# Handing GpSimd 124 or 127 rows of a tile instead of 96, and SyncE 4 or 1 instead of 32, in a two-layer graph network

## The chip, the core and the metric

The kernel runs on one core of a Trainium2 chip. The metric is the device time of one execution in microseconds (us). A core has five engines, named here as in the profile: PE (TensorE, matrix products; its weight loads are PEld), DVE (VectorE), ACT (ScalarE), POOL (GpSimd) and SP (SyncE, which only waits and issues DMAs). The DMAs of all of them are carried out by 16 DMA engines.

## The reference, cut to what matters

There are 12500 nodes with 64 values each and 400000 edges (src, dst), sorted by dst. Two layers follow each other, each with a residual and a layer norm:

```
edge_index = stack([src, dst])
x = layernorm(x + L0(x, edge_index))
x = layernorm(x + L1(x, edge_index))

L0:  x_i, x_j = x[dst], x[src]
     h = leaky(concat(x_i, x_j - x_i) @ W1 + b1, 0.01)
     h = leaky(h @ W2 + b2, 0.01)
     out = segment_sum(h, dst)

L1:  graph attention, 4 heads, with a loop edge for each node
     xw = x @ W;  logits = leaky(a_src[src] + a_dst[dst], 0.2)
     alpha = softmax of logits over the edges of each dst
     out = mean over heads of segment_sum(xw[src] * alpha, dst) + bias
```

What counts here is `x[src]`: for each of the 400000 edges a row of a node table in HBM has to be fetched by its number, once in each layer.

## The kernel before, in words

**Tiles, groups, super groups.** 128 edges are a tile (one edge per partition), TG = 8 tiles a group, GS = 8 groups a super group of TS = 64 tiles. There are 3125 tiles, so NS = 49 super groups; the last one, number 48, has only REST = 53 tiles. Rows of layer 0 are 384 bytes (`q_dram`, three bf16 parts of 64), rows of layer 1 are 276 bytes (`x_dram`, 69 floats). The buffer `big` has two halves (`half`, 0 for even and 1 for odd super groups), each for one super group.

**Who fetches.** GpSimd (`gathers`) gathers a tile with one indirect DMA, one row for each partition, with the row numbers in `idx`. It does so for all tiles of a super group but one. Tile `LENT[l]` (number 63, the last, in layer 0, and number 0 in layer 1) is lent to SyncE, which fetches its 128 rows one by one (`fetch_rows`), each with a DMA whose source offset it first loads into a register, 32 offsets at a time (`LOAD`), from a row of byte offsets (`place_dram`, brought to `numbers` by `row_numbers`). Of a second tile, `PART[l]` (number 62, the last that GpSimd gathers, in layer 0, and number 1, the first that it gathers, in layer 1), GpSimd gathers the first P - MORE = 96 rows and SyncE fetches the MORE = 32 others. So SyncE has ROWS = 160 rows in each super group. In super group 48 of layer 0 nothing is lent; in layer 1 it is.

**Order on SyncE, layer 0** (`landed`). For each of the 8 groups it first fetches the rows from `ROWCUT[r]` to `ROWCUT[r + 1]`, then waits until the group's gathers have landed (`slot`), then tells PE (`ready`). `ROWCUT` is 0, 32, 64, 96, 96, 128, 160, 160, so there are 32 rows ahead of groups 0, 1, 2, 4 and 5, and none ahead of 3 and 6. Ahead of group 7 it waits until all of its own rows are there. After group 1 it also brings the next super group's `idx`, `dstc` and `numbers`.

**Order on SyncE, layer 1** (`chunk1`). It waits for the super group before the last to have arrived (`gdone`), brings `idx` and `numbers`, waits until the first group of the buffer half is free (`buffer_free`), fetches 160 rows in a row, and then brings `dstc` and the segment flags.

**Order on GpSimd.** `gathers` waits for `idx`, then for each group until PE (layer 0, `z1`) or DVE (layer 1, `y1`) has read what the same place held two super groups ago, and issues its gathers. Nothing else is on its queue in the two layers.

**Who consumes.** In layer 0 PE waits for `ready` of each group. In layer 1 DVE waits in `arrived`, between groups 6 and 7 of a super group, for all gathers and all of SyncE's rows of the next one; its first instruction after that is the copy in L800. A layer has STEPS = 488 steps, one for each pair of group and block of 128 destinations that touch, about ten in a super group.

**Semaphores of SyncE's rows.** The rows of a super group go in turn to two semaphores `rows_here[l][half][0]` and `[1]`, 80 rows to each; the waiters ask for 8 * ROWS = 1280 more each time.

Of the kernel before, what the change touches and what calls it, by code (L numbers as in the profile page):

```python
# [23 lines left out]
N, E, D, H = 12500, 400000, 64, 4  # L24
P = 128
# [4 lines left out]
GS = 8  # L30
TS = TG * GS
# [23 lines left out]
LENT = (TS - 1, 0)  # L55
PART = (TS - 2, 1)
LOAD = 32
MORE = 32
ROWS = P + MORE
ROWB = (2 * BF, 4 * XW)  # L60
FOURS = -(-NB // 4)
# [5 lines left out]
def build(nc, x, src, dst, W1, b1, W2, b2, W, att_src, att_dst, bias, out, q_dram, x_dram, srcT_dram,  # L67
# [3 lines left out]
    ds = bass.ds  # L71
    ctx = ExitStack()
    with ctx:
# [73 lines left out]
        g0r = big[:, 0:TS * BF].bitcast(bf16).rearrange("p (t d) -> p t d", d=BF)  # L147
        g1 = big[:, 0:2 * TS * XW].rearrange("p (t d) -> p t d", d=XW)
# [21 lines left out]
        s = {n: sem("s_" + n) for n in names}  # L170
# [6 lines left out]
        rows_here = [[[sem(f"rows{l}{p}{a}") for a in range(2)] for p in range(2)] for l in range(2)]  # L177
# [60 lines left out]
        sgp, sgv = sem("sg_pe"), sem("sg_dve")  # L238
        places_of = [rowD[64:64 + NS, l * ROWS:(l + 1) * ROWS] for l in range(2)]
        u8 = mybir.dt.uint8  # L240
        tables = [t.bitcast(u8).rearrange("n d -> (n d)").rearrange("(a n) -> a n", a=1) for t in (q_dram, x_dram)]
        meaned = sem("ln_meaned")
        centred, squared, spread, rooted, normed = [sem(f"ln_{n}") for n in "centred squared spread rooted normed".split()]
# [25 lines left out]
        def apart(eng):  # L269

            eng.sem_inc(idle, 1)
# [43 lines left out]
        def _(sp):  # L315
# [23 lines left out]
            sp.dma_start(places_of[1][0:NS - 1, 0:P], whole_supers[:, 0:P]).then_inc(s["place_in"], 16)  # L339
            sp.dma_start(places_of[1][0:NS - 1, P:ROWS], whole_supers[:, 2 * P - MORE:2 * P]).then_inc(s["place_in"], 16)  # L340
            sp.dma_start(places_of[1][NS - 1:NS, 0:P], last_super[:, 0:P]).then_inc(s["place_in"], 16)
# [23 lines left out]
            at = dst.rearrange("(p c) -> p c", p=P)  # L365
# [15 lines left out]
            numbers = [rowD[32:33, k * ROWS:(k + 1) * ROWS] for k in range(2)]  # L381
# [10 lines left out]

            def fetch_rows(l, half, lo, hi):

                for a in range(lo, hi, LOAD):
                    offsets = nc.values_load_multi_w_load_instructions(  # L396
                        numbers[half][:, a:a + LOAD], [mybir.EngineType.SP], min_val=0, max_val=(N - 1) * ROWB[l],
                        skip_runtime_bounds_check_because="a node's number times the bytes of a row")[1]
                    for j, at in enumerate(offsets):
                        if l:  # L400
                            t, p = (LENT[1], a + j) if a < P else (PART[1], P - MORE + a + j - P)
                        else:
                            t, p = (LENT[0], a + j - MORE) if a >= MORE else (PART[0], P - MORE + a + j)
                        o = (g1 if l else g0r)[p:p + 1, half * TS + t, :].bitcast(u8)
                        sp.dma_start(o, tables[l][:, ds(at, ROWB[l])]).then_inc(rows_here[l][half][j % 2], 16)  # L405

            ROWCUT = [min(ROWS, LOAD * -(-ROWS * r // (LOAD * (GS - 1)))) for r in range(GS)]

            def landed(i, q, half, more, lent):

                apart(sp)
                n = TG
                if lent:
                    buffer_free(0, i)
                    sp.wait_ge(row_no[half], q * 16 + 16)
                    apart(sp)
                for r in range(GREST if final(i) else GS):
                    if lent and r < GS - 1:
                        fetch_rows(0, half, ROWCUT[r], ROWCUT[r + 1])
                    if lent and r == GS - 1:  # L420
                        for a in range(2):
                            sp.wait_ge(rows_here[0][half][a], q * (8 * ROWS) + 8 * ROWS)
                        n = TG - 1
                    if final(i):
                        n = min(TG, REST - r * TG)
                    sp.wait_ge(slot[half][r], q * (16 * (TG if r < GS - 1 else TG - 1)) + 16 * n)
                    sp.sem_inc(ready, 1)  # L427
                    if r == 1 and more:
                        chunk(0, i + 1, 1 - half)
                        row_numbers(0, i + 1, 1 - half) if more > 1 else None  # L430
                sp.sem_inc(gdone, 1)
# [56 lines left out]
        @block.gpsimd  # L488
        def _(pool):
            nc.gpsimd.iota(iotaf[:, :], [[1, P]], base=0, channel_multiplier=0,  # L490
                           allow_small_or_imprecise_dtypes=True).then_inc(s["cst"], 1)
            nc.gpsimd.iota(blk[:, :], [[P, NB]], base=0, channel_multiplier=0,
                           allow_small_or_imprecise_dtypes=True).then_inc(s["cst"], 1)
            nc.gpsimd.memset(ident[:, :], 0.0).then_inc(s["idn"], 1)
            pool.wait_ge(s["idn"], 1)
            nc.gpsimd.affine_select(out=ident[:, :], in_=ident[:, :], compare_op=ALU.not_equal, fill=1.0,
                                    base=0, pattern=[[-1, P]], channel_multiplier=1).then_inc(s["idn"], 1)
            for l in range(2):
                if l:
                    for c in range(NCH):  # L500
                        pool.wait_ge(meaned, c + 1)
                        y = x0[:, c * BC:(c + 1) * BC, :]
                        mm = mean[:, c * BC:(c + 1) * BC]
                        nc.gpsimd.tensor_tensor(y, y, mm.unsqueeze(2).to_broadcast([P, BC, D]), ALU.subtract
                                                ).then_inc(centred, 1)
                if l == 0:
                    pool.wait_ge(s["q_out"], 16 * (len(QCUT) - 1))
                    pool.wait_ge(s["bt"], 2)
                    pool.wait_ge(s["t_out"], 32)
                else:  # L510
                    pool.wait_ge(x_out, 16 * NCH)

                def gathers(i, q, half):
                    n = q + 1 + (0 if l == 0 else (NS - NS // 2 if half == 0 else NS // 2))
                    pool.wait_ge(idx_in[half], n * 16)

                    def steps_before(r):
                        gone = pool.value_load(Bt[0:1, ds(i * GS + r, 1)], min_val=0, max_val=NB - 1)  # L518
                        return pool.snap(i * GS + gone + (r + PAST - AHEAD))

                    free = steps_before(0)
                    for r in range(GREST if final(i) else GS):
                        pool.wait_ge(L[l]["y1" if l else "z1"], free)
                        apart(pool)
                        lent = LENT[l] if l or not (isinstance(i, int) and i == NS - 1) else TS
                        for t in range(r * TG, min(r * TG + TG, REST) if final(i) else r * TG + TG):
                            if t == lent:
                                continue
                            n = P - MORE if lent < TS and t == PART[l] else P
                            o = (g1 if l else g0r)[0:n, half * TS + t, :]  # L530
                            nc.gpsimd.indirect_dma_start(  # L531
                                o, None, x_dram if l else q_dram,
                                bass.IndirectOffsetOnAxis(ap=idx[0:n, half, t:t + 1], axis=0)
                            ).then_inc(gath[half] if l else slot[half][r], 16)
                            if t % TG == TG - 1 and r < GS - 1:
                                free = steps_before(r + 1)
                supers(pool, gathers)


        @block.vector  # L540
        def _(dve):
# [64 lines left out]
            for k in range(FOURS + 1):  # L606
                if k < FOURS:
                    n = min(4, NB - k * 4)
# [5 lines left out]
                if k:  # L614
                    n = min(4, NB - (k - 1) * 4)
# [177 lines left out]
            def arrived(i, q, half):  # L793

                dve.wait_ge(gath[half], q * (16 * (TS - 1)) + 16 * ((REST if final(i) else TS) - 1))
                for a in range(2):
                    dve.wait_ge(rows_here[1][half][a], q * (8 * ROWS) + 8 * ROWS)
                dve.sem_inc(gdone, 1)
                gt = g1[:, half * TS:(half + 1) * TS, D + 1:XW].rearrange("p (g j) h -> p j h g", j=TG)
                v.tensor_copy(edgeA[:, :, :].rearrange("p j (h g) -> p j h g", h=H), gt).then_inc(sgv, 1)  # L800
                dve.wait_ge(row_in, i * (16 * H) + 16 * H)
                v.tensor_scalar(rowF[0:GS, :], rowR[0:GS, 1:GE + 1], -1.0, None, ALU.is_lt).then_inc(sgv, 1)
# [621 lines left out]
```

## Time and profile before

| | us |
|---|---|
| median of the two runs | 8119.67 |
| their range | 8113.78 to 8125.56 |
| the profiled execution, its own time | 8100.71 |
| its span, first to last instruction | 8098.9 |
| first gather of layer 0 / last | 95.88 / 3937.81 |
| first gather of layer 1 / last | 4025.47 / 7881.12 |

Time is counted from the first instruction. The profiled execution is one of its own, 19 us under the median; durations below are taken from it. GpSimd's busy time is that of the instructions by which it makes its gathers' descriptors, not the time of the transfers.

### The profile page before, as it was taken

What the parts mean: (1) busy time and instruction counts of PE and PEld (TensorE: products, weight loads), DVE (VectorE), ACT (ScalarE), POOL (GpSimd) and SP (SyncE); (2) the same over time, 40 slices, a digit from 0 to 9 for tenths busy, and PEclk for the clock granted to TensorE, in tenths of its full rate; (3) what the DMA queues carried; (4) which work ended last, traced back from release to release, by engine and by line L of the source; (5) the groups of instructions that cost most, each with busy time, mean ns of one, the idle gap of its engine ahead of it and who ended that gap; (6) DMA issues with size and microseconds to landing.
All of it is one profiled execution on the core that took longest, in us unless ns stands there. A gap on an engine that the chain in (4) does not pass through costs nothing.

```text
span 8098.9 us, 241137 instructions
## 1 busy us (share of the span) xinstructions
PE 5847.1 (72%) x46756; PEld 4483.4 (55%) x46757; DVE 5627.8 (69%) x13489; ACT 3848.8 (48%) x10073; POOL 5836.5 (72%) x6169
## 2 busy tenths in 40 slices
PE   6787787877777777787646666666666667666667
PEld 5555555555555555555435555555555555555556
DVE  5555555555555555555648888888888888888887
ACT  4444444444444444444325445454544545445454
POOL 4777777777777777777577777777777777777770
PEclk8999999999999999999769889898988889889898
DMA  4222222222222222222221111211111111111110
GB/s 112 41 41 41 41 41 41 41 42 41 41 41 41 41 41 41 41 41 41 38 32 31 32 31 32 32 31 32 31 32 31 32 32 31 32 31 32 31 30 17
DMA packets 305347, 305.68 MB, mean 38 GB/s; under 512 B 199001, under 2 KB 203674, under 8 KB 304444
## 3 DMA queue, kind: packets, MB, share of 16 engines
q0 software_dynamic: 196896, 259.28, 18.0%
q1 hardware_dynamic: 105992, 39.88, 2.3%
q10 hardware_dynamic: 2068, 3.20, 0.1%
q14 instruction: 377, 3.09, 0.1%
q8 instruction: 14, 0.23, 0.0%
HBM read 285.52 MB, written 16.36 MB: 37 GB/s over the span
## 4 chain that ended last, share of the span: by engine, by line
POOL 46%; issue 24%; PE 13%; DVE 5%; SPq 5%; POOLq 3%; DVEq 2%; ACT 1%; DMA 1%; ACTq 0%
POOL big L531 46%; PE pu L1141 5%; SPq L405 3%; POOLq L518 3%; PE ps L1023 1%; PE pu L1037 1%; ACT ST L1261 1%; PE pu L1071 1%; PE ps L1060 1%; PE ps L1055 1%; SPq L396 1%; DVE state L870 1%; DVE ps L812 1%; DVE Y L841 1%; DVE rowD L817 0%
## 5 line engine op out<-in xcount | busy, mean ns | idle before, releaser
L531 POOL DMA_INDIRECT big<-q_dram,idx x3077 | 2904.9, 944 | 1031.9 <-issue 1030.4
L531 POOL DMA_INDIRECT big<-x_dram,idx x3076 | 2918.7, 949 | 971.0 <-issue 968.3
L1141 PE MATMUL pu<-Y,S 128*128 128x265 f32 x7856 | 2286.0, 439 | 1076.4 <-DVE state L870 1076.4
L1141 PEld LDWEIGHTS pu<-Y,S 128*128 128x128 f32 x7856 | 1581.6, 212 | 1434.0 <-issue 1156.2
L841 DVE TENSOR_TENSOR Y<-big,ps 128x1040 f32<-128x1040 f32 x982 | 1211.5, 1234 | 364.6 <-PE pu L1141 240.5
L640 DVE TENSOR_TENSOR S<-ps,few 128x1024 f32 x976 | 1194.9, 1224 | 158.3 <-DVE few L635 119.4
L680 DVE TENSOR_TENSOR ps<-ps,rowX 128x512 f32<-128x512 f32 x490 | 342.7, 699 | 1314.1 <-ACT rowX L1272 1314.1
L1261 ACT COPY ST<-ps 128x1024 bf16<-128x1024 bf16 x488 | 493.9, 1012 | 1276.1 <-PE ps L1023 1248.2
L1037 PE MATMUL pu<-rowX,S 128*128 128x192 bf16 x3928 | 549.5, 267 | 444.3 <-SPq L427 390.6
L1344 ACT COPY ST<-ps 128x1024 bf16<-128x1024 bf16 x489 | 494.4, 1011 | 608.4 <-PE ps L1164 569.2
L1037 PEld LDWEIGHTS pu<-rowX,S 128*128 (+1 forms) x3928 | 379.4, 99 | 596.9 <-issue 510.1
L1055 PE MATMUL ps<-big,identb 128*128 x2928 | 523.1, 287 | 255.2 <-ACT ST L1261 253.8
L1335 ACT CAST S<-S 128x512 f32 (+1 forms) x981 | 614.9, 627 | 0.0
L1060 PE MATMUL ps<-state,ST 128*128 x11712 | 607.6, 197 | 0.0
L1023 PE MATMUL ps<-identb,S 128*128 128x128 bf16 x3904 | 551.4, 236 | 60.1 <-issue 17.3
L1288 ACT ACTIVATE Y<-pu 128x512 f32<-128x512 f32 x489 | 292.0, 597 | 613.2 <-PE pu L1071 594.6
L1071 PE MATMUL pu<-edgeE,rowA 128*128 128x128 f32 x3912 | 568.8, 289 | 0.8 <-ACT rowA L1275 0.8
L1060 PEld LDWEIGHTS ps<-state,ST 128*128 128x128 bf16 x11712 | 517.5, 100 | 66.2
L1071 PEld LDWEIGHTS pu<-edgeE,rowA 128*128 128x128 f32 x3912 | 475.6, 192 | 112.7 <-issue 111.6
L1353 ACT ACTIVATE ps<-dw 128x32 f32<-128x32 f32 x490 | 98.5, 201 | 914.5 <-DVE dw L904 910.2
L1023 PEld LDWEIGHTS ps<-identb,S 128*128 x3904 | 377.8, 97 | 252.1 <-issue 146.5
L1055 PEld LDWEIGHTS ps<-big,identb 128*128 128x128 bf16 x2928 | 254.7, 98 | 418.5 <-issue 379.8
(182 smaller groups left out, 8194.9 us busy)
## 6 DMA issues: line engine op xcount, KB each, us to landing
big<-x_dram SPq DMA_DIRECT2D x7840, 0.3 KB
big<-q_dram SPq DMA_DIRECT2D x7680, 0.4 KB
big<-q_dram,idx POOLq DMA_INDIRECT x3077
big<-x_dram,idx POOLq DMA_INDIRECT x3076
rowX<-flag_dram SPq DMA_DIRECT2D x196, 32.0 KB
x_dram<-big SPq DMA_DIRECT2D x7, 483.0 KB, 6.8
idx<-srcT_dram SPq DMA_DIRECT2D x98, 32.0 KB
dstc<-dstT_dram SPq DMA_DIRECT2D x98, 32.0 KB
```

What stands on the lines that cost most here:

```text
L531: nc.gpsimd.indirect_dma_start(o, None, x_dram if l else q_dram, bass.IndirectOffsetOnAxis(ap=idx[0:n, half, t:t + 1], axis=0)).then_inc(g ...
L640: v.tensor_tensor(S[:, ds(buf, TG), :], iotas[k.l][:, :].unsqueeze(1).to_broadcast([P, TG, P]), rel[:, :].unsqueeze(2).to_broadcast([P, TG ...
L841: v.tensor_tensor(Y[:, rows, 0:UW].rearrange("p t (h d) -> p t h d", h=H), g1[:, ds(at + h * 4, 4), 0:D + 1].unsqueeze(2).to_broadcast([P, ...
L1023: last = t_.transpose(o[:, t * P:t * P + P], hot[:, t, :], identb[:, :])
L1037: last = t_.matmul(ps[6][:, 0:BF].rearrange("p (k d) -> p k d", k=3), hot[:, t, :], h2p[:, :, t * D:t * D + D], start=(t == 0), stop=(t == ...
L1055: t_.matmul(ps[4 + h][:, 0:256], identb[:, :], g0[:, ds(k.r * TG + (half * TS + 4 * h), 4), j, :], start=(j == 0), stop=False, skip_group_ ...
L1060: last = t_.matmul(ps[4 + h][:, t * D:t * D + D], ST[:, h * 4 + t, :], pq[:, 0, ds(k.b, 1), j, :], start=False, stop=(t == 3 and j == 2), ...
L1071: last = t_.matmul(ps[7][:, j * P:j * P + P], h1T[:, j, :], w2d[:, :], start=False, stop=(j == 3), skip_group_check=True)
L1141: last = t_.matmul(bank, Sf[:, t, :], Y[:, t, :], start=(t == 0), stop=(t == 7))
L1261: a_.copy(ST[:, :, :], ps[0][:, :].bitcast(bf16).rearrange("p (t n) -> p t n", t=TG)).then_inc(L[k.l]["sts"], 1)
L1335: a_.copy(Sf[:, h * 4:h * 4 + 4, :], S[:, ds(((k.sn + (3 - back)) % 3) * TG + 4 * h, 4), :]).then_inc(L[1][f"sf{h}"], 1)
L1344: a_.copy(ST[:, :, :], ps[0][:, :].bitcast(bf16).rearrange("p (t n) -> p t n", t=TG)).then_inc(m["sts"], 1)
```

## The change

SyncE's share of the second tile becomes `EXTRA[half]` rows, 4 in even and 1 in odd super groups, in place of 32; GpSimd gathers the first 124 or 127 rows of it in place of 96. Tile, place in the order and number of gathers stay. `MORE` becomes 4, so ROWS is 132 and a row of `place_dram` holds 132 offsets, of which odd super groups use 129 (`own`). `ROWCUT` becomes 0, 32, 64, 64, 96, 96, 128, 132, so that in layer 0 there are 32 rows ahead of groups 0, 1, 3 and 5, and the last 4 or 1 ahead of group 6. The waiters' counts follow from `share`.

```
-MORE = 32
+MORE = 4
+EXTRA = (4, 1)
...
+        def share(half, a):
+            return 16 * ((P + EXTRA[half] + 1 - a) // 2)
...
             def fetch_rows(l, half, lo, hi):
 
+                extra = EXTRA[half]
+                own = range(P + MORE) if extra == MORE else \
+                    range(MORE - extra, P + MORE) if l == 0 else list(range(P)) + list(range(P + MORE - extra, P + MORE))
                 for a in range(lo, hi, LOAD):
-                    offsets = nc.values_load_multi_w_load_instructions(
-                        numbers[half][:, a:a + LOAD], [mybir.EngineType.SP], min_val=0, max_val=(N - 1) * ROWB[l],
-                        skip_runtime_bounds_check_because="a node's number times the bytes of a row")[1]
-                    for j, at in enumerate(offsets):
-                        if l:
-                            t, p = (LENT[1], a + j) if a < P else (PART[1], P - MORE + a + j - P)
-                        else:
-                            t, p = (LENT[0], a + j - MORE) if a >= MORE else (PART[0], P - MORE + a + j)
-                        o = (g1 if l else g0r)[p:p + 1, half * TS + t, :].bitcast(u8)
-                        sp.dma_start(o, tables[l][:, ds(at, ROWB[l])]).then_inc(rows_here[l][half][j % 2], 16)
-
-            ROWCUT = [min(ROWS, LOAD * -(-ROWS * r // (LOAD * (GS - 1)))) for r in range(GS)]
+                    part = own[a:a + LOAD]
+                    for run in ([e for e in part if e < P], [e for e in part if e >= P]) if l else (part,):
+                        if not run:
+                            continue
+                        offsets = nc.values_load_multi_w_load_instructions(
+                            numbers[half][:, run[0]:run[-1] + 1], [mybir.EngineType.SP], min_val=0,
+                            max_val=(N - 1) * ROWB[l],
+                            skip_runtime_bounds_check_because="a node's number times the bytes of a row")[1]
+                        for e, at in zip(run, offsets):
+                            if l:
+                                t, p = (LENT[1], e) if e < P else (PART[1], e - MORE)
+                            else:
+                                t, p = (LENT[0], e - MORE) if e >= MORE else (PART[0], P - MORE + e)
+                            o = (g1 if l else g0r)[p:p + 1, half * TS + t, :].bitcast(u8)
+                            sp.dma_start(o, tables[l][:, ds(at, ROWB[l])]
+                                         ).then_inc(rows_here[l][half][list(own).index(e) % 2], 16)
+
+            ROWCUT = [min(ROWS, LOAD * -(-P * r // (LOAD * (GS - 1)))) for r in range(GS - 1)] + [ROWS]
...
-                            sp.wait_ge(rows_here[0][half][a], q * (8 * ROWS) + 8 * ROWS)
+                            sp.wait_ge(rows_here[0][half][a], q * share(half, a) + share(half, a))
...
-                            n = P - MORE if lent < TS and t == PART[l] else P
+                            n = P - EXTRA[half] if lent < TS and t == PART[l] else P
...
-                    dve.wait_ge(rows_here[1][half][a], q * (8 * ROWS) + 8 * ROWS)
+                    dve.wait_ge(rows_here[1][half][a], q * share(half, a) + share(half, a))
```

## Rows read from the trace of the kernel before

**Rows 1.** Busy time and share of the span of each engine, whole kernel.
```profile
PE 5847.1 (72%) x46756; PEld 4483.4 (55%) x46757; DVE 5627.8 (69%) x13489; ACT 3848.8 (48%) x10073; POOL 5836.5 (72%) x6169
```

**Rows 2.** Groups by line, POOL: count | busy us, mean ns | idle before, releaser.
```profile
L531 POOL DMA_INDIRECT big<-q_dram,idx x3077 | 2904.9, 944 | 1031.9 <-issue 1030.4
L531 POOL DMA_INDIRECT big<-x_dram,idx x3076 | 2918.7, 949 | 971.0 <-issue 968.3
```

**Rows 3.** Waits of POOL: us in total, times, longest; 110 to 3940, then 4060 to 7885 us.
```profile
POOL big L531 <- issue: 933.7, 3062, 0.3
POOL big L531 <- PE ps L1060: 1.5, 5, 0.3
...
POOL big L531 <- issue: 929.7, 3048, 0.3
POOL big L531 <- DVE Y L841: 2.7, 9, 0.3
```

**Rows 4.** Timeline of POOL, layer 0, over the ends of two super groups.
```profile
2061.38 0.94 POOL L531 DMA_INDIRECT big<-q_dram,idx  x1 [0.30 <-issue]
2062.62 0.91 POOL L531 DMA_INDIRECT big<-q_dram,idx  x1 [0.30 <-issue]
2063.84 0.96 POOL L531 DMA_INDIRECT big<-q_dram,idx  x1 [0.30 <-issue]
2065.10 0.94 POOL L531 DMA_INDIRECT big<-q_dram,idx  x1 [0.30 <-issue]
...
2141.25 0.92 POOL L531 DMA_INDIRECT big<-q_dram,idx  x1 [0.30 <-issue]
```

**Rows 5.** Timeline of POOL, layer 1, over the starts of two super groups.
```profile
6162.13 0.94 POOL L531 DMA_INDIRECT big<-x_dram,idx  x1 [0.30 <-issue]
6163.38 0.92 POOL L531 DMA_INDIRECT big<-x_dram,idx  x1 [0.30 <-issue]
6164.60 0.96 POOL L531 DMA_INDIRECT big<-x_dram,idx  x1 [0.30 <-issue]
6165.86 1.02 POOL L531 DMA_INDIRECT big<-x_dram,idx  x1 [0.30 <-issue]
...
6242.10 0.92 POOL L531 DMA_INDIRECT big<-x_dram,idx  x1 [0.30 <-issue]
```

**Rows 6.** DMA queue of GpSimd's gathers: packets, MB, share of 16 engines' span.
```profile
q0 software_dynamic: 196896, 259.28, 18.0%
```

**Rows 7.** Timeline of SP's queue, layer 0: start us, us, DMAs issued.
```profile
2071.17 23.00 SPq L405 DMA_DIRECT2D big<-q_dram  x64
2094.52 0.36 SPq L377 DMA_DIRECT2D idx<-srcT_dram  x1
...
2098.07 10.73 SPq L405 DMA_DIRECT2D big<-q_dram  x32
```

**Rows 8.** Timeline of SP's queue, layer 1, from one fetch to the next.
```profile
6058.42 60.36 SPq L405 DMA_DIRECT2D big<-x_dram  x160
6118.88 0.36 SPq L463 DMA_DIRECT2D dstc<-dstT_dram  x1
...
6121.21 0.36 SPq L455 DMA_DIRECT2D idx<-srcT_dram  x1
...
6136.53 61.05 SPq L405 DMA_DIRECT2D big<-x_dram  x160
```

**Rows 9.** Chain that ended last, in order of time: landing of a 96-row gather.
```profile
2062.62 2.38 DMA big<-q_dram,idx
```

**Rows 10.** Waits of PE, 110 to 3940 us: us in total, times, longest.
```profile
PE pu L1037 <- SPq L427: 390.6, 73, 37.1
```

**Rows 11.** All of L427 (`ready`), then PE's timeline at the end of layer 0.
```profile
L427 SPq EVENT_SEMAPHORE  x391: 17/17/28, 115.3 to 3940.3; - x196
...
3943.45 1.13 PE L1037 MATMUL pu<-rowX,S 128*128 128x192 bf16 x8
```

**Rows 12.** Waits of DVE, 4400 to 7885 us; then DVE's timeline at the last arrival.
```profile
DVE edgeA L800 <- DMA big<-x_dram,idx: 19.3, 18, 2.0
...
7893.05 0.40 DVE L800 COPY edgeA<-big 128x256 f32<-128x256 f32 x1
```

**Rows 13.** Timeline of POOL, first gathers of layer 1 and last of both.
```profile
3937.81 0.94 POOL L531 DMA_INDIRECT big<-q_dram,idx  x1 [0.30 <-issue]
...
4025.47 5.72 POOL L531 DMA_INDIRECT big<-x_dram,idx  x1 [33.11 <-issue]
...
7881.12 0.94 POOL L531 DMA_INDIRECT big<-x_dram,idx  x1 [0.30 <-issue]
```

## The prediction

> **What bounds the kernel now.** I read the engines' shares first [rows 1]. PE and POOL are both at 72% and DVE is at 69%, so shares name no bound. The groups by line [rows 2] show that almost all of POOL's busy time is 3077 + 3076 = 6153 gathers of some 0.945 us. The waits of POOL [rows 3] settle it. In both layers the idle time before a gather is "issue", never longer than 0.3 us, and PE or DVE is named as releaser 5 and 9 times, for no more than the same 0.3 us. So POOL never stands waiting for a free buffer or for `idx` in the steady state: it issues gather after gather, one each 0.944 + 0.305 = 1.249 us (933.7 / 3062 = 0.305).
>
> The timelines confirm it over whole super groups. From 96-row gather to 96-row gather it takes 2141.25 - 2062.62 = 78.63 us in layer 0 [rows 4] and 6242.10 - 6163.38 = 78.72 us in layer 1 [rows 5], 63 gathers of 1.248 us each time. With the first gather at 95.88 us (table above) and the rest from [rows 13], the span falls into 95.9 ahead of the stream, 3841.9 of layer 0's stream, 87.7 between, 3855.6 of layer 1's stream and 217.8 behind it. The two streams are 95% of the span. The number of gathers and their order stay. Therefore the question is what POOL pays for one gather of 124 or 127 rows, and next whether something now hidden comes out.
>
> A second thing is close to the bound in layer 1. DVE waits for the landing of the last gather at only some arrivals, 18 times in 3485 us and 19.3 us in all [rows 12]. A faster POOL could therefore gain only about 19 us there, while a slower POOL is felt in full after at most as much.
>
> **Part 1, POOL's instruction.** Layer 0 has 48 partial gathers, 24 in even and 24 in odd super groups; layer 1 has 49, 25 and 24, as super group 48 has one too. That makes 49 gathers that go from 96 to 124 rows and 48 that go from 96 to 127. The trace has the two shapes side by side. The 96-row gather is the one that takes 0.91 to 0.92 us in both layers, the last of its super group in layer 0 [rows 4] and the first in layer 1 [rows 5]; a 128-row one takes 0.94. Start to start it is 2063.84 - 2062.62 = 1.22 against 1.249 us, and the gather after it takes 1.26, so that 32 rows fewer save 0.017 us net. If the cost goes by the number of rows, the change loses nearly all of this: 97 x 0.017 = **+1.6 us**.
>
> The trace shows 128 and 96 rows only. On the queue of the gathers 196896 / 6153 = 32 packets belong to one gather [rows 6], two for each of 16 engines; 128 and 96 are multiples of 16, and 124 and 127 aren't. What POOL pays for a count that doesn't split evenly by 16 must be bounded from both sides. From below: everything that 8 rows for each engine don't explain (0.944 - 8 x 0.0145 = 0.828 us, with 0.029 us / 2 rows = 0.0145 us for each row deeper on each engine) is work for each engine, and fewer engines would be cheaper; that is the rival "fewer engines". From above: the rows go to one engine and POOL pays by the depth, or until they are moved; those are the rivals "depth" and "drain". I take the row-count value, +1.6 us, because both rows in hand say that the instruction is nearly all fixed cost.
>
> Here the Trainium skill speaks against the change. What the row shows is 32 packets for a gather of either kind, all 16 engines at work [rows 6]. The page "DMA: Bandwidth & Descriptors", section "Why a DMA increments its semaphore by 16 and not by 1", says that a DMA uses the largest number of engines up to 16 that divides its outer dimension, with 127 partitions going to a single engine, but also that on trn2 some direct copies from GpSimd spread uneven counts over all 16. By the first of these 124 rows go to 4 engines with 31 each and 127 to 1; by the second nothing changes against 128 rows. The sum would be the rival "depth" by the one, and +1.6 us by the other.
>
> **Part 2, landing.** The gathers' packets hold 18.0% of 16 engines for 8098.9 us, 23325 us in all, for 6153 x 128 rows less 97 x 32, or 784480 rows: 0.030 us a row [rows 6]. A 96-row gather lands 2.38 us after its start [rows 9]. On one engine, 127 rows would need 127 x 0.030 = 3.8 us, some 3.6 us later than 6 rows; 31 rows 0.9 us. In layer 0 this is the last gather of its super group, so SP's `ready` for group 7 and its next `fetch_rows` would slide by that much. The cover is PE's slack: 390.6 us of waiting for `ready` in the layer [rows 10], 8.0 us per super group. If the cover were gone, it would cost 24 x 3.6 + 24 x 0.7 = 103 us. It isn't even on POOL's path, since POOL waits for PE's reading two super groups later [rows 3]. In layer 1 the partial gather is the first of its super group, 78 us ahead of `arrived`. Gathers behind it on the same engine catch up within some gathers, as each engine is busy for 18%. Cost 0.
>
> **Part 3, SP.** It has 28 or 31 rows fewer per super group, 24 x 28 + 24 x 31 + 25 x 28 + 24 x 31 = 2860 of 15520. In layer 0 32 rows take 10.73 us to issue besides the load of their offsets (2094.52 - 2071.17 = 23.4 us for 64 with one load between) [rows 7], so one block of about 12.5 us goes. In its place a short load and 4 rows or 1, at 10.73 / 32 = 0.34 us each, come ahead of group 6, 10 us and more before the wait ahead of group 7. SP signals some groups of layer 0 earlier by up to 12 us. POOL gains nothing by it, as it never waited for SP; `idx` for the next super group has 40 us to spare and is not moved later. At the end of layer 0 PE starts its last full turn at 3943.45 us, 3.1 us behind the last `ready` at 3940.3 [rows 11]. An earlier PE could get back up to those 3 us once; the last super group itself isn't changed. In layer 1 160 rows take 60.4 us; 132 take about 50 [rows 8]. The fetch ended at 6118.88, but the arrival of that super group waits for the gather started at 6162.13 [rows 5], so 43 us of slack become 53. `dstc`, the flags and `idx` behind the fetch come earlier, and `idx` at 6121.21 was 42 us ahead of its first use at 6163.38. Gain between 0 and 3 us; I take 1.
>
> **Part 4, the start of layer 1.** Its first gather is a partial one, 5.72 us long amid DVE's big copies [rows 13]. One such instruction, a few us at most either way; I take 0.
>
> **The sum.** +1.6 - 1 = about +1 us on the profiled execution's 8100.71 us. On the median of the runs, 8119.67, which is 19 us above that execution, it gives 8121 us.
>
> **The rivals.**
>
> *Depth (slower).* The rows are dealt equally to as many engines as divide the count, and POOL writes them row after row for one engine. Then its instruction grows by 0.0145 us for each row deeper than 6: even 49 x 25 x 0.0145 = 17.8 us, odd 48 x 121 x 0.0145 = 84.2 us, together +102 us, all on the path, or **8222 us**. For it: the slope of 0.0145 us is real [rows 4, 5]. Against it: the same slope reads as 0.9 ns a row, whichever engine gets it. The page "DMA: Bandwidth & Descriptors" of the Trainium skill, by its rule of divisors (same section), would lead to this result. It decides from about 0.3 us for each odd gather on.
>
> *Drain (slower).* POOL must also wait until the one engine has moved its rows, for room in that engine's queue. Odd 48 x (3.76 - 0.24) = 169 us, even 49 x (0.92 - 0.24) = 33 us: +202 us, **8322 us**, 2.5% slower. Nothing in the profile shows POOL waiting for transfers: a gather lands 2.4 us after its start [rows 9], and the next starts after 1.25 us.
>
> *Fewer engines (faster).* If the fixed 0.828 us is 16 times 0.052 us, one share for each engine, a gather on 4 engines saves 0.62 us and one on 1 engine 0.78 us. Layer 0 gains 24 x 0.62 + 24 x 0.78 = 34 us, layer 1 no more than DVE's 19 us [rows 12]: **8067 us**. Against it: 196896 packets are 32 for each gather without a remainder, for 96 rows as for 128 [rows 6], so the packets don't follow the rows, and POOL may have to address 16 engines for any count.
>
> *The relief of SP pays.* It would if POOL or DVE waited for SP, and [rows 3] and [rows 12] show neither; this case is within the forecast's 3 us.
>
> **How the numbers follow.** Row-count cost, 8121 us: 57%. Depth: 26%, with values anywhere between 8140 and 8230. Drain: 6%. Fewer engines: 10%. Else: 1%. The range from 8102 (the low run of before less some us of noise and gain) to 8232 holds the first two, 83%. About 2%, 162 us, is what a measurement of this kernel can tell from no change; only drain passes it on the slow side, and no case reaches it on the fast one.
>
> **What the profile after would show.** The forecast is right if the partial gathers take 0.94 us and super groups 78.65 us in both halves. Depth shows as a gather of about 2.7 us once in each odd super group and 1.3 us in each even one, with the period of odd ones at 80.4. Drain shows 0.3 us of idle time before the next gather grown to some us. Fewer engines shows partial gathers of 0.2 to 0.4 us. SP should have 4 blocks of 32 per super group in layer 0 and fetches of 50 us in layer 1. The prediction is wrong if POOL's idle time before gathers is no longer "issue", or if PE's wait for `ready` grows past 8 us a super group at group 7.

## The result, and the profile after

The changed kernel takes 8222.77 us (median of 2 runs, 8221.67 to 8223.87) against 8119.67 us before: a ratio of 1.0127, with an interval of 1.0083 to 1.0171. It is about 1.3% slower. That lies in the predicted range, but not where the forecast stood: 8121 us was the likeliest value, and the time came out at that of the rival "depth", 8222 us. The range held only because it took that rival in.

The page of the changed kernel, with the lines that answer to [rows 1], [rows 2] and [rows 6]. GpSimd's line is L545 now.

```profile
PE 5867.3 (71%) x46756; PEld 4500.2 (55%) x46757; DVE 5640.0 (69%) x13489; ACT 3853.2 (47%) x10073; POOL 5938.0 (72%) x6169
...
q0 software_dynamic: 205760, 260.66, 18.0%
...
L545 POOL DMA_INDIRECT big<-q_dram,idx x3077 | 2953.6, 960 | 1031.4 <-issue 1027.7
L545 POOL DMA_INDIRECT big<-x_dram,idx x3076 | 2971.5, 966 | 971.1 <-issue 962.3
```

POOL's gathers are as many as before, their idle time is the same to 1 us, and their busy time grew by 48.7 us in layer 0 and 52.8 us in layer 1. So POOL still never waits, and each added microsecond of its instructions is in the span. Which instructions they are shows the timeline of POOL. In layer 0 (answers to [rows 4]), first the end of an odd super group with its gather of 127 rows, then that of an even one with 124:

```profile
1845.46 0.94 POOL L545 DMA_INDIRECT big<-q_dram,idx  x1 [0.30 <-issue]
1846.71 2.55 POOL L545 DMA_INDIRECT big<-q_dram,idx  x1 [0.30 <-issue]
1849.56 0.96 POOL L545 DMA_INDIRECT big<-q_dram,idx  x1 [0.30 <-issue]
...
1926.98 1.29 POOL L545 DMA_INDIRECT big<-q_dram,idx  x1 [0.30 <-issue]
1928.58 0.96 POOL L545 DMA_INDIRECT big<-q_dram,idx  x1 [0.30 <-issue]
```

In layer 1 (answers to [rows 5]), the start of an odd super group and of an even one:

```profile
5766.69 2.55 POOL L545 DMA_INDIRECT big<-x_dram,idx  x1 [0.31 <-issue]
5769.55 1.21 POOL L545 DMA_INDIRECT big<-x_dram,idx  x1 [0.31 <-issue]
...
5847.26 1.29 POOL L545 DMA_INDIRECT big<-x_dram,idx  x1 [0.30 <-issue]
5848.86 1.17 POOL L545 DMA_INDIRECT big<-x_dram,idx  x1 [0.31 <-issue]
```

The instruction grew from 0.91 to 1.29 us for 124 rows and to 2.55 us for 127 rows, and it is the same in both layers, though a row has 384 bytes in one and 276 in the other. What POOL pays for is therefore not the bytes.

The profiled execution is 121.0 us longer than that of before. By POOL's first and last gathers it falls into:

| stretch | before | after | difference |
|---|---|---|---|
| ahead of the first gather | 95.9 | 95.4 | -0.5 |
| layer 0's gathers | 3841.9 | 3890.6 | +48.6 |
| between the layers' gathers | 87.7 | 93.7 | +6.0 |
| layer 1's gathers | 3855.6 | 3908.4 | +52.8 |
| behind the last gather | 217.8 | 231.9 | +14.1 |

The partial gathers explain 24 x 0.38 + 24 x 1.63 = 48 us of layer 0 and 25 x 0.38 + 24 x 1.63 = 49 us of layer 1. The 6.0 us between the layers are a second effect, found below. The 14.1 us at the end don't come from the change. The same stretch of work in the two kernels (here the windows over its last 113 and 125 us) ran at different granted clocks: PE took 10.9 us longer for the same work, and DVE took the same time. The third window is that of the kernel with 128 rows, described below, whose total is that of the kernel before; it is like the second. The columns are the window and its length, PE, PEld, DVE, ACT and POOL busy, granted clock, DMA share and GB/s.

```profile
7986.00:8099.00 113.00, 87.33 (x589) 85.18 (x588) 77.81 (x122) 38.06 (x71) 0.00 (x0) 0.73 0.12 29
```

```profile
8095.00:8220.00 125.00, 98.27 (x588) 95.75 (x588) 77.86 (x120) 38.00 (x71) 0.00 (x0) 0.67 0.11 26
```

```profile
7990.00:8115.00 125.00, 98.30 (x588) 95.78 (x588) 78.31 (x122) 37.98 (x71) 0.00 (x0) 0.67 0.11 26
```

The clock changes between its two levels, 1.2 and 2.4 GHz; 0.73 and 0.67 are the shares granted over the stretch. The profiled execution of before is the one that stands out: its stretch behind the last gather is 217.8 us long, and that of all eight other profiled kernels is 231 to 233. If it were always that short in the kernel before, the kernel with 128 rows, with its 232.9 us, would be 15 us slower in the median; it is 1 us slower. Its runs over all comparisons spread from 8100.92 to 8135.96 us. The medians, 103 us apart, are the better measure.

### The profile page after: what moved, and what is told of

It reads as the page before. It is cut to its first block, busy times and chain, and to the rows that moved or that the text cites. A ratio compares the mean times of both kernels' runs of the same rounds, so it can differ in the third digit from the quotient of the medians.

```text
span 8219.9 us, 235440 instructions
## 1 busy us (share of the span) xinstructions
PE 5867.3 (71%) x46756; PEld 4500.2 (55%) x46757; DVE 5640.0 (69%) x13489; ACT 3853.2 (47%) x10073; POOL 5938.0 (72%) x6169
## 3 DMA queue, kind: packets, MB, share of 16 engines
q0 software_dynamic: 205760, 260.66, 18.0%
## 4 chain that ended last, share of the span: by engine, by line
POOL 43%; issue 23%; PE 14%; DVE 7%; SPq 4%; DVEq 3%; POOLq 3%; DMA 1%; ACT 1%; ACTq 0%
POOL big L545 43%; PE pu L1155 7%; POOLq L532 2%; SPq L418 2%; SPq L408 2%; DVE state L884 1%; DVE Y L855 1%; DVE ps L826 1%; PE pu L1051 1%; PE ps L1037 1%; DVE rowD L831 1%; DMA big<-x_dram,idx 1%; ACT ST L1275 1%; PE ps L1074 1%; PE pu L1085 1%
## 5 line engine op out<-in xcount | busy, mean ns | idle before, releaser
L545 POOL DMA_INDIRECT big<-q_dram,idx x3077 | 2953.6, 960 | 1031.4 <-issue 1027.7
L545 POOL DMA_INDIRECT big<-x_dram,idx x3076 | 2971.5, 966 | 971.1 <-issue 962.3
```

What stands on the lines that cost most here:

```text
L545: nc.gpsimd.indirect_dma_start(o, None, x_dram if l else q_dram, bass.IndirectOffsetOnAxis(ap=idx[0:n, half, t:t + 1], axis=0)).then_inc(g ...
```

## The experiments

All start from the changed kernel; ratios are to runs of the kernel before on the same chip. k below is the number of engines that a count of rows splits over evenly (the largest divisor up to 16), depth is rows / k, the number of rows that each of them gets.

**The offset loads of odd super groups aligned again.** In odd super groups of layer 0 SyncE's rows start at column 3 of their row of offsets, since 3 of the 4 columns for the second tile are GpSimd's. The loads of 32 offsets (L408) of the changed kernel in an odd, and then in an even super group of layer 0; ns are least, median and most:

```profile
L408 SPq TENSOR_LOAD <-rowD x5: 450/6636/6654, 1777.8 to 1848.5; - x5
...
L408 SPq TENSOR_LOAD <-rowD x5: 483/2033/2044, 1855.1 to 1913.5; - x5
```

The edit:

```
-                    part = own[a:a + LOAD]
+                    part = own[a:a + LOAD] if l else [e for e in range(a, a + LOAD) if e in own]
...
-                            numbers[half][:, run[0]:run[-1] + 1], ...
+                            numbers[half][:, run[0] if l else a:run[-1] + 1], ...
...
-                        for e, at in zip(run, offsets):
+                        for e, at in zip(run, offsets if l else offsets[run[0] - a:]):
```

> The change with one thing taken back: in odd super groups of layer 0 each load of 32 offsets starts at a multiple of 32 in their row again, not at column 3 (the first block then brings 29 rows, the last 4). GpSimd's gathers stay at 124 and 127 rows. In the changed kernel those loads took 6.64 us against 2.03 us in even super groups. Theory 'depth' says that GpSimd's stream sets the time: partial gathers stay at 1.29 and 2.55 us and the ratio to the kernel before stays near 1.013. Theory 'late ready' says that the 6.0 us by which the gap between the two layers' streams grew (87.7 to 93.7 us) come from the slow loads, which make SyncE's ready signals late: then the gap falls back to about 88 us and the total by 6 us. If the late landing of the 127-row gather makes that gap, it stays at about 93 us.

Measured: 1.0116 (1.01 to 1.0131). The same row of this kernel, odd super group:

```profile
L408 SPq TENSOR_LOAD <-rowD x5: 479/2039/2044, 1780.8 to 1836.7; - x5
```

What that does at the end of layer 0 is seen on POOL's first instruction of the layer norm, which waits for PE and DVE to finish the layer. The number in brackets is POOL's idle time since its last gather; the rows are those of the kernel before, the changed one and this one.

```profile
3961.94 5.28 POOL L504 TENSOR_TENSOR state<-state,edgeA 128x896 f32<-128x896 f32 x3 [23.19 <-DVE edgeA L723]
```

```profile
4015.91 5.28 POOL L518 TENSOR_TENSOR state<-state,edgeA 128x896 f32<-128x896 f32 x3 [29.01 <-DVE edgeA L737]
```

```profile
4017.69 5.28 POOL L518 TENSOR_TENSOR state<-state,edgeA 128x896 f32<-128x896 f32 x3 [23.66 <-DVE edgeA L737]
```

The wait goes back from 29.0 to 23.7 us, so the slow loads made it and the late landing of the 127-row gather didn't. The gap between the two layers' gathers goes back with it, from 93.7 to 88.9 us. In total this is 6 us, less than the runs can tell. The partial gathers still take 2.55 and 1.29 us, and the ratio stays: SyncE isn't where the 1.3% come from.

**124 rows in every super group.**

```
-EXTRA = (4, 1)
+EXTRA = (4, 4)
```

> 124 rows gathered in every super group, 4 rows by SyncE. Theory 'depth' (GpSimd pays 0.0135 to 0.015 us for each row deeper than 6 on the engine that gets most rows; 124 rows are 31 on each of 4 engines): all 97 partial gathers take 1.29 us, 97 x 0.375 = 36 us over the kernel before, ratio 1.0045 (1.004 to 1.006). Theory 'uneven' (a count that is no multiple of 16 costs a fixed extra, on the mean of the changed kernel about 1.0 us): 97 us, ratio 1.012.

Measured: 1.0041 (1.0028 to 1.0055). A partial gather of an even super group of this kernel:

```profile
1912.34 1.29 POOL L545 DMA_INDIRECT big<-q_dram,idx  x1 [0.30 <-issue]
```

All 97 take this. As depth says; a fixed price for uneven counts would have given 1.012.

**128 rows, no split tile.**

```
-MORE = 4
-EXTRA = (4, 1)
+MORE = 0
+EXTRA = (0, 0)
```

The copies that put the second tile's offsets into `place_dram` go too.

> No split tile at all: GpSimd gathers all 128 rows, SyncE fetches the lent tile only (128 rows). This is SyncE's relief without a price on GpSimd's side. Theory 'depth': 128 rows are 8 deep on 16 engines, the gather takes 0.944 us, 97 x 0.017 = +1.6 us, ratio 1.000. Rival 'relief pays': if less work on SyncE is worth anything, it shows here as a gain, at most some 3 us at the end of layer 0. Theory 'uneven' says nothing against it: ratio 1.000 too.

Measured: 1.0002 (0.9993 to 1.0011). SyncE's 32 rows fewer per super group are worth nothing that the runs can tell; their interval, -6 to +9 us, can't exclude the 3 us at the end of layer 0, and the gap between the layers' gathers is 87.1 us against 87.7. The split tile of the kernel before was worth as little: its ordinary gathers take 0.944 us and its 96-row ones 0.915.

**126 and 120 rows.**

```
-MORE = 4
-EXTRA = (4, 1)
+MORE = 8
+EXTRA = (2, 8)
```

> 126 rows in even super groups, 120 in odd ones. Neither is a multiple of 16, but 126 is 14 x 9 and 120 is 15 x 8. Theory 'depth': 0.915 + 3 x 0.0145 = 0.96 us for 126 and 0.94 us for 120, together some 49 x 0.03 + 48 x 0.02 = 2 to 3 us, ratio 1.000. Theory 'uneven': both cost like the changed kernel's, 1.0 us more each, ratio 1.012. If GpSimd pays by the number of engines left out and not by depth, 126 and 120 cost next to nothing too, and only other counts can tell.

Measured: 1.0009 (1.0 to 1.0018). Of this kernel a 120-row gather and the one after it, then a 126-row one and the one after it:

```profile
1828.30 0.98 POOL L545 DMA_INDIRECT big<-q_dram,idx  x1 [0.31 <-issue]
1829.59 0.98 POOL L545 DMA_INDIRECT big<-q_dram,idx  x1 [0.30 <-issue]
...
1907.03 0.98 POOL L545 DMA_INDIRECT big<-q_dram,idx  x1 [0.30 <-issue]
1908.31 0.97 POOL L545 DMA_INDIRECT big<-q_dram,idx  x1 [0.30 <-issue]
```

126 rows, one short of the costliest count, are nearly as cheap as 128. The expected 0.94 us for 120 was a miss: 8 deep on 15 engines costs 0.04 us more than 8 deep on 16. An uneven count has a price besides its depth, but a small one. In even super groups of this kernel SyncE's rows start at column 6, and its loads of 32 offsets are slow there again (6.5 to 6.8 us); the total doesn't show it.

**127 rows in every super group**, with aligned loads.

```
-EXTRA = (4, 1)
+EXTRA = (1, 1)
```

> 127 rows gathered in every super group, with the offset loads kept at multiples of 32. Theory 'depth': all 97 partial gathers take 2.55 us as the odd ones of the changed kernel, 97 x 1.633 = 158 us over the kernel before, ratio 1.0195 (1.018 to 1.021), and the gap between the layers' streams stays at 88 to 89 us although both halves now land 4 us late. Rival 'parity': if the 2.55 us belong to the odd half (its place in the buffer, its semaphore) and not to the count, the even ones stay at 1.29 us and the ratio near 1.012.

Measured: 1.0194 (1.018 to 1.0207), and 2.55 us for all partial gathers in both halves. The gap between the layers is 88.1 us in spite of late landings in all super groups.

**127 and 97 rows**, both primes, aligned loads.

```
-MORE = 4
-EXTRA = (4, 1)
+MORE = 32
+EXTRA = (1, 31)
```

> 127 rows in even super groups, 97 in odd ones (SyncE fetches 1 and 31). Both counts are primes, so both go to one engine, 127 and 97 deep. Theory 'depth', by the line through 31 deep (1.290 us) and 127 deep (2.548 us), 13.1 ns a row: 2.55 us and 1.290 + 66 x 0.0131 = 2.15 us. Rival 'engines left out' (the price goes by how few engines the rows are dealt to: 16, 4 and 1 in the runs so far): both take 2.55 us. Rival 'rows': fewer rows, 97, cost what 96 cost, 0.92 us. Total by depth: 49 x 1.633 + 48 x 1.24 = 139 us, ratio 1.017.

Measured: 1.017 (1.0154 to 1.0186). First a 97-row gather, then one of 127:

```profile
1854.79 2.15 POOL L545 DMA_INDIRECT big<-q_dram,idx  x1 [0.30 <-issue]
...
1934.71 2.56 POOL L545 DMA_INDIRECT big<-q_dram,idx  x1 [0.30 <-issue]
```

This is the run that separates depth from the number of engines: one engine both times, and 97 rows cost 2.15 us as the line had it. Against the 96-row gather of before, one row more costs 1.23 us.

**125 and 123 rows**, one run.

```
-MORE = 4
-EXTRA = (4, 1)
+MORE = 5
+EXTRA = (3, 5)
```

> 125 rows (5 engines x 25) in even super groups, 123 (3 x 41) in odd ones. Theory 'depth', same line: 1.290 - 6 x 0.0131 = 1.21 us and 1.290 + 10 x 0.0131 = 1.42 us. Rival 'engines left out' in steps of engines instead of depth: from 14 engines (0.98 us) over 4 (1.29) to 1 (2.55) it would put 5 and 3 engines at about 1.26 and 1.7 us. Also: 133 offsets in a row put the second row's start off a multiple of 8 bytes, so the offset loads of odd super groups are slow in layer 1 as well (6.6 us); SyncE's fetch there grows from 50 to 68 us, still 20 us and more ahead of the arrival, and should cost nothing in layer 1. Total 49 x 0.30 + 48 x 0.51 = 39 us plus up to 6 at the end of layer 0.

Measured: 8175.79 us in the one run, beside 8132.79 us for the median of before on that chip. A 123-row gather, then one of 125:

```profile
1836.72 1.41 POOL L545 DMA_INDIRECT big<-q_dram,idx  x1 [0.30 <-issue]
...
1916.04 1.20 POOL L545 DMA_INDIRECT big<-q_dram,idx  x1 [0.30 <-issue]
```

The slow loads are there in layer 1 too (6.74 us at most in an odd super group) and DVE isn't late by them: layer 1's gathers take 3885.7 us from first to last, 30 us more than before, of which 25 x 0.28 + 24 x 0.50 = 19 us are the partial ones and 3076 x 0.003 = 9 us its ordinary gathers, 0.947 us each at the median in this execution. The multiple of 8 bytes in the expectation isn't the border: in layer 0 the even super groups of this kernel start at column 2, byte 8, and their loads take 6.5 to 6.7 us too.

## Why the prediction was right or wrong

**What bounds the kernel: right.** POOL issues without a break, and whatever its instructions cost is in the span. The waits of POOL after the change, in the two layers:

```profile
POOL big L545 <- issue: 931.5, 3055, 0.3
POOL big L545 <- PE ps L1074: 3.7, 12, 0.3
...
POOL big L545 <- issue: 924.7, 3032, 0.3
POOL big L545 <- DVE Y L855: 8.8, 29, 0.3
```

DVE is now the one with slack. It waits for the landing of a super group 32 times, 50.6 us in all, in place of 18 times and 19.3 us [rows 12]:

```profile
DVE edgeA L814 <- DMA big<-x_dram,idx: 50.6, 32, 3.0
```

**POOL's instruction: wrong, and this is the step that failed.** The prediction put it as "I take the row-count value, +1.6 us, because both rows in hand say that the instruction is nearly all fixed cost". Both rows in hand were for counts that use 16 engines, so rows and depth went together in them, and they couldn't speak for one against the other. Extrapolating along rows was a choice, not a reading. The term measured 97 us in place of 1.6. The mechanism that made it dear, depth on one engine, was in hand and was given 26%. What the runs show, layer 0, POOL's busy time of one gather:

| rows | k x depth | measured us | 0.885 + 0.0131 x depth |
|---|---|---|---|
| 96 | 16 x 6 | 0.915 | |
| 128 | 16 x 8 | 0.944 | |
| 120 | 15 x 8 | 0.985 | 0.990 |
| 126 | 14 x 9 | 0.979 | 1.003 |
| 125 | 5 x 25 | 1.196 | 1.212 |
| 124 | 4 x 31 | 1.290 | 1.291 |
| 123 | 3 x 41 | 1.409 | 1.422 |
| 97 | 1 x 97 | 2.148 | 2.156 |
| 127 | 1 x 127 | 2.548 | 2.549 |

The line is drawn through 31 and 127 deep; the other counts that don't use all 16 engines weren't used for it and lie within 0.024 us. The two that do use 16 lie 0.05 us under it. The rival's slope of 14.5 ns, from a difference of 0.029 us, came out at 13.1 ns, and its sum of 102 us at 97.

The bytes on GpSimd's queue show what is written. The rows that GpSimd took over are 1416 of 384 bytes and 1444 of 276, 0.94 MB, but the queue moved 260.66 - 259.28 = 1.38 MB more. The other 0.44 MB are just what it takes if all 16 engines get an entry at every step of the depth, with 4 bytes moved where there is no row: (48 x (16 x 127 - 127) + 49 x (16 x 31 - 124)) x 4 bytes = 0.439 MB. The same account, with the k of the table, gives the queue's MB of all the other kernels to 0.01: 260.32 for 124, 261.01 for 127, 260.30 for 128, 260.15 for 126 and 120, 260.45 for 127 and 97, 260.33 for 125 and 123. The sizes of the packets in the trace say it directly. In the kernel with 127 rows throughout, the 48 partial gathers of layer 0 are 11 packets of 4224 bytes (11 rows of 384) and one of 2304 (6 rows) each, which is 127 rows for one engine. To each of the 528 large ones come 15 packets of 44 bytes, 11 places of 4 bytes for every other engine, 7920 in all. (Besides, each gather has 16 packets of 4 bytes, before as after, so the 32 packets of [rows 6] are one with rows and one of 4 bytes for each engine.) So 16 entries are made for each step, whether they carry a row or not, and POOL's time goes by the step. The division itself is the rule of the Trainium skill, page "DMA: Bandwidth & Descriptors", section "Why a DMA increments its semaphore by 16 and not by 1": the largest number up to 16 that divides the count. These runs agree with it for gathers; the exception for direct copies that the page adds, a spread of 127 over all 16, they don't show for gathers.

**The rivals.** Depth was right in mechanism and nearly in size. That its total, 8222 us, met the measured median to 1 us is in part luck: the gathers gave 97 of its 102 us, and the 6 us between the layers and some 4 more in layer 1 weren't in it. Drain is out: POOL doesn't wait for the move. Rows of 384 and 276 bytes cost the same 2.55 us, and the landing comes 7.10 us after the start of the 127-row gather, when POOL has long gone on to the next ones:

```profile
1846.71 7.10 DMA big<-q_dram,idx
```

Fewer engines is out: the price rises as they get fewer. That the relief of SyncE pays, by more than the few us that its interval leaves, is out by the kernel with 128 rows.

**Landing: the size off, the cover right.** The forecast was some 3.6 us later than a 96-row gather; it was 7.10 - 2.38 = 4.7 us [rows 9], of which 1.6 us are the longer instruction. The cover held, as the kernels with aligned loads show. PE's wait for `ready`, which the prediction named as a sign, did pass 8.0 us a super group:

```profile
PE pu L1051 <- SPq L441: 444.4, 88, 36.9
```

That is 9.1 us a super group. But the layer is 48.6 us longer and PE has the same work in it, so nearly all of the 53.8 us more is time that POOL's longer stream left it; POOL waited for nothing by it.

**SyncE: wrong in layer 0, right in layer 1.** The step said that it signals earlier and gains up to 3 us once. Counted from the end of a group's last gather instruction, at the median, the signal for group 2 of even super groups comes 9.4 us earlier and those for groups 4 and 5 come 3 us earlier, but those for groups 0, 1 and 3 come 3 us later. In odd ones four loads at 6.64 in place of 2.04 us take 18 us longer, more than the block saved, and all signals but that for group 2 are 3 to 16 us later. So PE is handed the last groups late: +6.0 us between the layers. The term was -1. I had counted the loads and not looked at where they start. In layer 1 the fetch fell from 61 to 49.8 us, and nothing came of it, as said:

```profile
5739.40 49.84 SPq L418 DMA_DIRECT2D big<-x_dram  x129
```

**Not accounted for in full.** Layer 1's gathers grew by 4 us beyond the partial ones. The gather behind a partial one takes 1.17 to 1.21 us where it took 0.96 [rows 5], and lies beside DVE's work on the new super group. In the mean over layer 1, it and the one behind it take 1.14 and 0.97 us where they took 0.96 and 1.00, so a small part has only moved from one to the other. That DVE's copy in L814 does it was not tried.

## What to carry to other kernels

Where an engine issues without a break, the price of one of its instructions at the new shape is the whole prediction, and two shapes of the same class say nothing of another class: ask what the count divides into before extrapolating along it. For a gather by GpSimd keep the number of rows a multiple of 16, or at least one with a divisor near 16; 126 rows cost 0.98 us, 127 cost 2.55. And when a row of a table is cut at a new column, look at where its register loads now start: in these runs starts at a multiple of 16 bytes were fast and the others slow.

## What the runs showed of the hardware that was not expected

- A gather's instruction on GpSimd costs 13.1 ns for each row of depth on the engine with the most rows, and a count that doesn't split over all 16 engines up to 0.04 us besides (0.985 us for 15 x 8 against 0.944 for 16 x 8).
- The queue moves 4 bytes for each place that has no row, on engines that otherwise take no part: 15 packets of 44 bytes beside each packet of 11 rows of a 127-row gather.
- A load of 32 registers on SyncE takes 2.03 us from one start and 6.64 us from another. The two halves' offsets lie one behind the other. Counted in bytes from the start of the first, loads from 0, 528, 544 and 640 and from there on in steps of 128 took 1.9 to 2.3 us in the traces, and those from 8, 24, 532 and 540 and in the same steps took 6.5 to 6.9 us. The fast starts are multiples of 16 bytes and the slow ones aren't; that this is the border is read from these starts alone.
- Ordinary gathers take 0.944 us at the median in some executions and 0.947 in others (the aligned kernel, the one with 127 rows throughout, and the one with 125 and 123), and the 127-row gather 2.548 and 2.552 with them. Between the profiled executions of the changed and the aligned kernel that makes some 14 us over all ordinary gathers; 124 rows throughout cost 35.
